# The first group of a mixture of experts prepared in the slots of the attention stage before it

**Profile.** The page is one execution under the profiler, slowest core; times in us unless marked ns, Lnnn a source line. Parts: engine busy times, 40 slices in busy tenths (PEclk is TensorE's granted clock), DMA queues, the critical chain, the costliest instruction groups (busy, mean ns, idle before and its releaser), DMA issues.

```text
span 975.6 us, 18078 instructions
## 1 busy us (share of the span) xinstructions
PE 902.7 (93%) x7536; PEld 668.0 (68%) x7536; DVE 446.3 (46%) x1362; ACT 346.8 (36%) x636; POOL 214.2 (22%) x227
## 2 busy tenths in 40 slices
PE   5989989989999989999988999995899999999995
PEld 5868767856566535787767778873567767677673
DVE  4675667545442432656554555663221520522313
ACT  0254556623333121555543444442213122222211
POOL 7252354360002000333243433421000000000000
PEclk9999989999999957999999999997799999999998
DMA  9560000000000000000000000000000000000000
GB/s 289 169 232 15 1 2 1 2 1 1 0 1 1 1 0 1 2 1 2 2 1 1 2 2 2 1 2 1 1 1 1 17 1 1 17 1 1 17 1 16
DMA packets 8557, 19.75 MB, mean 20 GB/s; under 512 B 3026, under 2 KB 5969, under 8 KB 8222
## 3 DMA queue, kind: packets, MB, share of 16 engines
q1 hardware_dynamic: 6258, 16.77, 5.2%
q0 software_dynamic: 1088, 1.09, 0.5%
q10 hardware_dynamic: 1132, 0.76, 0.3%
HBM read 17.20 MB, written 1.55 MB: 19 GB/s over the span
## 4 chain that ended last, share of the span: by engine, by line
PE 55%; issue 33%; DVE 7%; ACT 3%; POOL 1%; POOLq 0%; DVEq 0%; ACTq 0%
PE bank L1682 6%; PE bank L1527 4%; PE bank L1263 4%; PE bank L1445 3%; PE bank L1457 3%; PE bank L1619 3%; PE bank L1542 3%; PE bank L1607 2%; PE bank L1657 2%; PE bank L1342 2%; PE bank L1633 2%; PE bank L1677 2%; PE bank L1664 1%; PE bank L1266 1%; PE bank L1331 1%
## 5 line engine op out<-in xcount | busy, mean ns | idle before, releaser
L1493 PEld LDWEIGHTS bank<-w_m,work 128*126 128x126 f32 x768 | 124.2, 188 | 9.7 <-issue 9.7
L1485 PE MATMUL bank<-xt,w_m 64*128 64x504 f32 x576 | 129.3, 598 | 0.0
L1493 PE MATMUL bank<-w_m,work 128*126 128x192 f32 x768 | 129.3, 328 | 0.0
L1249 ACT ACTIVATE work<-bank,w_mb 128x504 f32<-128x504 f32 x96 | 60.0, 677 | 193.4 <-PE bank L1485 193.4
L1485 PEld LDWEIGHTS bank<-xt,w_m 64*128 64x128 f32 x576 | 55.0, 190 | 61.8 <-issue 61.8
L980 DVE SCALAR_TENSOR_TENSOR work<-bank,pe_,work 126x192 f32<-126x192 f32 x64 | 23.7, 413 | 152.2 <-PE bank L1493 152.1
L407 POOL TENSOR_TENSOR rstd<-var,halves 126x4 f32<-126x4 f32 x4 | 4.0, 1007 | 282.2 <-DVE var L442 282.2
L305 POOL TENSOR_TENSOR zstd<-zvar,halves 126x12 f32<-126x12 f32 x16 | 36.6, 2286 | 97.5 <-DVE zvar L926 97.5
L299 POOL TENSOR_SCALAR_AFFINE_SELECT work<-work 126x1512 f32<-126x1512 f32 x16 | 24.5, 1529 | 122.6 <-ACT work L1184 122.6
L1184 ACT ACTIVATE work<-bank 126x1512 f32<-126x1512 f32 x32 | 45.8, 1430 | 11.6 <-PE bank L1619 11.6
L1263 PE MATMUL bank<-p_sb,work 128*128 128x196 f32 x192 | 37.4, 346 | 9.8 <-DVE work L486 9.8
(11 more groups left out here) (277 smaller groups left out, 1718.7 us busy)
## 6 DMA issues: line engine op xcount, KB each, us to landing
w_m<-m_w SPq DMA_DIRECT2D x2, 2304.0 KB, 20.7
work<-tokw SPq DMA_DIRECT2D x3, 960.0 KB, 10.4
p_sb<-p SPq DMA_DIRECT2D x3, 768.0 KB, 17.2
out<-stream SPq DMA_DIRECT2D x4, 378.0 KB
w_f<-f_w SPq DMA_DIRECT2D x2, 576.0 KB
vec<-vecs SPq DMA_DIRECT2D x1, 850.5 KB
p_sb<-p SPq DMA_DIRECT2D x3, 256.0 KB, 11.5
w_x<-x_w SPq DMA_DIRECT2D x2, 384.0 KB
```

The lines of the kernel that those rows point to most:

```text
L1249: nc.scalar.activation(hid[:, f, :], bank[:, 2 + 4 * (pair % 2) + f % 2, 0:GT], ACT.Relu, bias=w_mb1[:, e, f:f + 1]).then_inc(S("n_hid"), 1)
L1485: ins = mm(bank[:, 2 + 4 * (pair % 2) + h, 0:GT], w[rows, c, p, :], xt3[rows, c, :], start=(c == 0), stop=(c == NH - 1))
L1493: ins = mm(bank[0:T, 4 + t // 2, t % 2 * D:(t % 2 + 1) * D], hid[:, f, t * T:(t + 1) * T], w[:, f, :], start=(f == 0), stop=(f == FC - 1))
```

**Old kernel.**

| | before |
|---|---|
| time, median of 3 runs | 982.58 us (980.79 to 992.41) |
| time of the profiled execution | 977.34 us |
| its span in the profile | 975.6 us |
| mean granted TensorE clock | 0.959 |
| TensorE busy with matmuls | 902.7 us (93%) |
| VectorE busy | 446.3 us (46%) |
| ScalarE busy | 346.8 us (36%) |
| GpSimd busy | 214.2 us (22%) |

**Computes.**

```python
def _L1_ffn_ref(src, frac, Wq, bq, ..., W1, b1, W2, b2):
    ...                                   # standard attention over z-scored logits, 12 heads of 16
    x = _layernorm(src + attn, ln1_g, ln1_b)
    gate_scores = jax.nn.softmax(x @ Wg.T + bg, axis=-1)
    top2_val, top2_idx = jax.lax.top_k(gate_scores, 2)
    combine = (jax.nn.one_hot(top2_idx, E, dtype=x.dtype) * top2_val[..., None]).sum(axis=-2)
    h = jax.nn.relu(jnp.einsum('btd,edf->ebtf', x, W1) + b1[:, None, None, :])
    y = jnp.einsum('ebtf,efd->ebtd', h, W2) + b2[:, None, None, :]
    ff = jnp.einsum('ebtd,bte->btd', y, combine)
    return _layernorm(x + ff, ln2_g, ln2_b)

def reference(...):
    h = _L0_tok_ref(...)                  # 49 image tokens for each of 16 batches
    h = jnp.concatenate([h, _L0_txt_ref(...)], axis=1)      # and 77 text tokens: 126, of 192 channels
    h = h + _L0_attn_ref(_layernorm(h), ...)
    h = h + _L0_ffn_ref(_layernorm(h), ...)
    h = h + _L1_attn_ref(_layernorm(h), ...)
    h = h + _L1_ffn_ref(_layernorm(h), ...)
    return h
```

**Change tried.** Group 0 of the mixture is prepared in slots of the standard attention. The deviations are worked out for four batches at a time, after slots 5, 9, 13 and 17, with GpSimd's power after slots 6, 10 and 14 and after the stage. VectorE normalises and scales the rows of group 0 after slot 9 and writes the doubled rows after slots 10 and 11, into a tile `pairs` of its own, in `fbuf`. TensorE transposes them after slots 14 and 15, into banks 4 and 7, and ScalarE copies them there. After slot 16 come the gate products and the first hidden pair of expert 0; the second pair waits for the last sum of the attention. The diff, cut to its core:

```diff
--- before.py
+++ after.py
@@ -130,6 +130,7 @@
         acc = work[0:T, FC * GT:FC * GT + G * D].rearrange("p (t d) -> p t d", t=G)
         twice = work[0:T, FC * GT + G * D:FC * GT + 3 * G * D].rearrange("p (t c r d) -> p t c r d", t=G, c=NH, r=2)
         xt3 = sb("xt3", [128, NH, GT])
+        pairs = fbuf[0:T, 0:2 * G * D].rearrange("p (t c r d) -> p t c r d", t=G, c=NH, r=2)
 
 
         st = sb("st", [T, B, 6])
@@ -250,6 +251,9 @@
         def out_bank(k, t):
             return (0 if k == NG - 1 else 4) + t // 2
 
+        def mixture_bank(g, t):
+            return (4, 7)[t % 2] if g == 0 else t % 2
+
         def inside(k):
 
             return not isinstance(k, int) or 0 <= k < B
@@ -401,7 +405,9 @@
                     inverse_deviation(T, G, s - G - 2)
                     pool.wait_ge(S("rstd_ready"), rs[0])
                 standard_slot(s - LEAD)
-            inverse_deviation(T, B)
+                if s - LEAD in (6, 10, 14):
+                    inverse_deviation(T, G, s - LEAD - 6)
+            inverse_deviation(T, G, B - G)
             with pool.Fori(0, NG) as g:
                 pool.wait_ge(S("m_var"), g + 1)
                 nc.gpsimd.tensor_tensor(rstd[:, 0:G], var[:, 0:G], halves[:, 0, 0:G], ALU.pow).then_inc(S("m_rstd"), 1)
@@ -645,8 +651,8 @@
             def gelu_gain():
                 done(nc.vector.tensor_tensor(xs[:], xs[:], vec[:, V_L2G, :].unsqueeze(1).to_broadcast([T, G, D]), ALU.mult))
 
-            def doubled(shift, r):
-                nc.vector.tensor_tensor(twice[:, :, :, r, :], xs[:].rearrange("p t (c d) -> p t c d", d=HK),
+            def doubled(shift, r, dst=twice):
+                nc.vector.tensor_tensor(dst[:, :, :, r, :], xs[:].rearrange("p t (c d) -> p t c d", d=HK),
                                         vec[:, shift, :].rearrange("p (c d) -> p c d", d=HK).unsqueeze(1).to_broadcast([T, G, NH, HK]),
                                         ALU.add).then_inc(S("n_xs"), 1)
 
@@ -739,16 +745,19 @@
                                                   ALU.subtract, ALU.mult)
                 ins.then_inc(S("x_xs"), 1)
 
-            def doubled_tokens(g, scale, shift):
-
+            def mixture_rows(g):
+
+                dve.wait_ge(S("rstd_ready"), ready[g])
                 dve.wait_ge(S("n_xs"), 2 * (NG + g))
                 for t in range(G):
                     ins = normalise(xs[:, t, :], x1[:, 4 * g + t, :], T, 4 * g + t)
                 done(ins)
-                done(nc.vector.tensor_tensor(xs[:], xs[:], vec[:, scale, :].unsqueeze(1).to_broadcast([T, G, D]), ALU.mult))
+                done(nc.vector.tensor_tensor(xs[:], xs[:], vec[:, V_N1G, :].unsqueeze(1).to_broadcast([T, G, D]), ALU.mult))
+
+            def mixture_pairs(g, r):
+
                 dve.wait_ge(S("n_xtmm"), G * (NG + g))
-                doubled(shift, 0)
-                doubled(shift, 1)
+                doubled(V_N1B, r, pairs)
...
@@ -956,16 +965,22 @@
                 if inside(s - 2):
                     count_attended("g", s - 2)
 
+            ready = []
             for s in range(FILL, B + 2 + LEAD):
                 causal_slot(s)
                 if s >= G + 1 and (s - 1) % G == 0 and inside(s - G - 1):
                     stats[0] += G
                     deviations(T, G, 1e-5, s - G - 1)
-                standard_slot(s - LEAD)
+                q = s - LEAD
+                standard_slot(q)
+                if q in (5, 9, 13, 17):
+                    stats[0] += G
+                    ready.append(deviations(T, G, 1e-5, q - 5))
+                if q == 9:
+                    mixture_rows(0)
+                if q in (10, 11):
+                    mixture_pairs(0, q - 10)
             dve.wait_ge(S("g_sum"), B)
-
-
-            counted_norms()
...
-                    start = twice[:, t, :, 0, :] if e == 0 else acc[:, t, :].rearrange("p (c d) -> p c d", d=HK)
+                    start = pairs[:, t, :, 0, :] if e == 0 else acc[:, t, :].rearrange("p (c d) -> p c d", d=HK)
...
-                    doubled_tokens(g + 1, V_N1G, V_N1B)
+                    mixture_rows(g + 1)
+                    mixture_pairs(g + 1, 0)
+                    mixture_pairs(g + 1, 1)
...
-            doubled_tokens(0, V_N1G, V_N1B)
...
@@ -1112,11 +1128,11 @@
             for s in range(-4, B):
                 kernel_slot(s)
 
-            def doubled_tokens(g):
-
-                for t in range(G):
+            def doubled_tokens(g, ts=range(G)):
+
+                for t in ts:
                     act.wait_ge(S("n_xtmm"), B + G * g + t + 1)
-                    nc.scalar.copy(xt3[:, :, t * T:(t + 1) * T], bank[:, t % 2, 0:NH * T].rearrange("p (c t) -> p c t", c=NH)).then_inc(S("n_xt"), 1)
+                    nc.scalar.copy(xt3[:, :, t * T:(t + 1) * T], bank[:, mixture_bank(g, t), 0:NH * T].rearrange("p (c t) -> p c t", c=NH)).then_inc(S("n_xt"), 1)
 
@@ -1229,28 +1245,35 @@
                 if inside(s + 1):
                     take_shifted("g", s + 1)
 
+            def expert_hidden(g, e, f):
+                pair = FP * (E1 * g + e) + f // 2
+                act.wait_ge(S("n_hmm"), FP * NG + pair + 1)
+                nc.scalar.activation(hid[:, f, :], bank[:, 2 + 4 * (pair % 2) + f % 2, 0:GT], ACT.Relu, bias=w_mb1[:, e, f:f + 1]).then_inc(S("n_hid"), 1)
+
             nc.scalar.activation(spare[:], ident[0:1, 0:1], ACT.Gelu)
             act.wait_ge(S("weights_in"), 16 * NW)
             for s in range(NG + 1):
                 network_slot(s)
             for s in range(FILL, B + 2 + LEAD):
                 causal_slot(s)
-                standard_slot(s - LEAD)
-
+                q = s - LEAD
+                standard_slot(q)
+                if q in (14, 15):
+                    doubled_tokens(0, (2 * q - 28, 2 * q - 27))
+                if q == 16:
+                    expert_hidden(0, 0, 0)
+                    expert_hidden(0, 0, 1)
 
             def mixture_slot(g):
                 for e in range(E1):
                     if e == 1:
                         act.wait_ge(S("m_lg"), g + 1)
                         nc.scalar.activation(lg[:, :, 0:E1], lg[:, :, 0:E1], ACT.Exp).then_inc(S("m_exp"), 1)
-                    for f in range(FC):
-                        pair = FP * (E1 * g + e) + f // 2
-                        act.wait_ge(S("n_hmm"), FP * NG + pair + 1)
-                        nc.scalar.activation(hid[:, f, :], bank[:, 2 + 4 * (pair % 2) + f % 2, 0:GT], ACT.Relu, bias=w_mb1[:, e, f:f + 1]).then_inc(S("n_hid"), 1)
+                    for f in range(2 if E1 * g + e == 0 else 0, FC):
+                        expert_hidden(g, e, f)
                 if g + 1 < NG:
                     doubled_tokens(g + 1)
 
-            doubled_tokens(0)
             for g in range(NG):
                 mixture_slot(g)
 
@@ -1473,8 +1496,19 @@
                     if t >= 2:
                         pe.wait_ge(S("n_xt"), B + G * g + t - 1)
                     for c in range(NH):
-                        ins = nc.tensor.transpose(bank[:, t % 2, c * T:(c + 1) * T], twice[:, t, c, :, :].rearrange("p r d -> p (r d)"), ident[0:T, 0:T])
+                        ins = nc.tensor.transpose(bank[:, mixture_bank(g, t), c * T:(c + 1) * T], pairs[:, t, c, :, :].rearrange("p r d -> p (r d)"), ident[0:T, 0:T])
                     ins.then_inc(S("n_xtmm"), 1)
+
+            def gates(g):
+                pe.wait_ge(S("n_xt"), B + G * g + G)
+                for r in range(G // 2):
+                    for c in range(NH):
+                        for h in range(2):
+                            rows = slice(HK * h, HK * h + HK)
+                            t = 2 * r + h
+                            ins = mm(bank[0:T, h, r * E1:(r + 1) * E1], xt3[rows, c, t * T:(t + 1) * T], w_gate[rows, c, :],
+                                     start=(c == 0), stop=(c == NH - 1))
+                ins.then_inc(S("m_logits"), 1)
 
             def hidden_pair(w, p, pair):
 
@@ -1789,26 +1823,28 @@
             pe.wait_ge(S("tail_ready"), 2)
             for s in range(FILL, B + 2 + LEAD):
                 causal_slot(s)
-                standard_slot(s - LEAD)
-
+                q = s - LEAD
+                standard_slot(q)
+                if q in (14, 15):
+                    pe.wait_ge(S("g_prod"), B)
+                    doubled_tokens(0, (2 * q - 28, 2 * q - 27))
+                if q == 16:
+                    pe.wait_ge(S("late_in"), 16 * len(late))
+                    gates(0)
+                    hidden_pair(w_m1[:, 0], 0, 0)
 
             def mixture_slot(g):
-                pe.wait_ge(S("n_xt"), B + G * g + G)
-                for r in range(G // 2):
-                    for c in range(NH):
-                        for h in range(2):
-                            rows = slice(HK * h, HK * h + HK)
-                            t = 2 * r + h
-                            ins = mm(bank[0:T, h, r * E1:(r + 1) * E1], xt3[rows, c, t * T:(t + 1) * T], w_gate[rows, c, :],
```

(10 more changed lines are left out.)

**After the run.** Faster: a run takes 1.1% less time than it did.

The changed kernel takes 971.94 us (median of 20 runs, 966.7 to 983.33) against 981.95 us before (20 runs, 978.02 to 992.5). The ratio is 0.9893, 95% interval 0.9867 to 0.9919: 10.5 us off 981.95, between 8.0 and 13.1. Ratios compare undisturbed runs only and so can differ a little from the ratio of the medians.

A forecast was written before the change was run, and what follows sets the result against it. TensorE was taken as the bound, waiting on a serial chain between attention and mixture: 12.2 to 17 us off, 4.4 given back, leaving 8 to 12.5, centre 11 off 982.6; predicted 971 us, range 965 to 978.

The forecast's parts named there:

- The gain at the boundary: Between attention's last projection and the second hidden pair: pair starts at 680.1 or 684.9 instead of 697.1, 12.2 to 17 us off.
- what is given back: Inside the attention's slots, where TensorE has almost no idle time: the inserted work costs together 4.4 us.
- The gates and the first pair: Before the last projection after the change: 3.9 us at full clock, 7.8 at half.
- the slot before the last projection: TensorE leaves it at 674.6 us, after the 0.45 us wait before the projection; no gain counted there.
- the burst of rows: In the normalising slot: VectorE gets about 3.4 us against a 1.02 us wait, so about 2.4 reach TensorE.
- the deviations after slot 13: Deviations of a later slot in the attention: may cost TensorE 0.8 us, an estimate less the wait filled.
- the transposes: Moved into attention slots: may cost 1.2 us, estimated from half of 2.95 less the waits they fill.
- The first pair before the projection: At the attention's end: pair and projection both counted before the second pair; no separate size for their order.
- The rival: it is the clock: At the boundary, half clock was priced with the chain, as second pair at 680.1 or 684.9 us; no separate chance.
- The way to be slower: VectorE's insertions stall slots fully, some 10 us, clock low through gates: about 986 us; over 2% slower had chance 0.02.

**Why the prediction was right.**

**The main cause in the two traces is the serial chain between the attention's last sum and the mixture's first products, for which TensorE no longer waits.** Before, its last projection started at 675.03 us and the transposes of group 0 at 685.91, behind the statistics, a power on GpSimd of 2.90 us, the normalising, the gain and the doubling; TensorE stood idle for 9.23 us of that. After, group 0 is ready by then, its gates and first pair stand before the projection, and the second pair starts 1.36 us after the projection starts, instead of 22.1 us. These rows, the first three of the kernel before and the last of the changed one, are what the sum below is counted from (start, length, engine, line, operation, [idle before]):

```profile
670.23 1.49 PE L1657 MATMUL bank<-work,vpad 126*32 126x126 f32 x24 [0.54 <-DVE x L881]
...
678.72 2.90 POOL L280 TENSOR_TENSOR rstd<-var,halves 126x16 f32<-126x16 f32 x1 [19.22 <-DVE var L442]
...
697.15 1.25 ACT L1249 ACTIVATE work<-bank,w_mb 128x504 f32<-128x504 f32 x2 [7.78 <-PE bank L1485]
```

```profile
677.39 0.85 PE L1691 MATMUL bank<-work,vpad 126*32 126x126 f32 x24 [0.54 <-DVE x L890]
```

From the attention's last values product to the second pair TensorE needed 26.92 us before (670.23 to 697.15, where ScalarE's first activation marks the end of the first pair) and 10.17 after (677.39 to 687.56). Of the 16.75 us between them, 9.5 are the way behind the projection (10.88 to the transposes, now 1.36 to the second pair), 8.8 of them idle time, 3.5 the transposes with their handover, which now stand in earlier slots, 2.0 the gates and the first pair (7.73 and 5.75) and 1.7 the slot's own work. The last two are the higher clock, but for a wait of 0.45 us before the projection that the gates now fill.

**At the medians the chain is a part of the gain, and a higher clock goes with the rest.** With only VectorE's and GpSimd's part moved, the path from the projection to the second pair was 9.2 us shorter, yet the kernel took 976.2 us, 0.9961 (0.9933 to 0.9989) of the kernel before: about 3.8 us. With the transposes and gates in the slots as well it took 971.5 (0.9906, 0.9871 to 0.9940), with the whole change 971.9 (0.9893, 0.9867 to 0.9919), so TensorE's part brings another 4 to 7 us. Read at one mean clock, the times say something else: at 0.955 to 0.957 the span is 978.7 us in the kernel before (median of 18 runs), 975.1 in the changed one (5 runs) and 974.5 with only VectorE's and GpSimd's part moved (4 runs). At the same mean clock the change is thus worth 3 to 4 us, and moving TensorE's part nothing more that shows. If the 9.2 us of half clock that the kernel before spends waiting are counted as free, at 0.37 us each (below), it is some 7. The rest of the 10.5 us, 3.5 to 7, goes with the clock (an estimate from these figures). What in the change raises the clock is not shown.

**The gain at the boundary, forecast as 12.2 to 17 us before what is given back.** Measured from the stage's first values product, the second pair starts 144.7 us later instead of 157.0: 12.3 less, net. With the 4.4 us given back that is 16.7 gross, near the forecast's upper end, which was meant for full clock throughout. The gates and the first pair did not run so: they took 5.75 us, midway between the 3.9 and 7.8 of the forecast. What made up for it is a term that the forecast had at nothing: the slot before the last projection ran at full clock too, and the gates started 3.06 us after its values product, where the forecast left the 4.35 of before (670.23 to 674.6). In one execution of a variant whose clock never fell there (the same kernel, with the deviations of batches 8 to 11 worked out later) the net was 16.1 us (140.9), 0.6 of it a stall less, and above the 12.6 that the forecast had as its most. The measured net of 12.3 lies within the forecast's 7.8 to 12.6, whose middle is 10.2; the forecast took 11, and 982.6 less 11 is 971.6, where it says 971. Measured: 971.94. That it was met so closely owes something to errors that cancel. The two profiled executions differ by 9.3 us in span instead of 12.3, since the one after came to the stage 2.8 us later, by work that the change doesn't touch; the ratio of all runs gives 10.5.

**What is given back, forecast as 4.4 us.** The last values product comes 4.4 us later than before on the stage's own scale (134.51 instead of 130.11 us after the first). Of it the burst of rows took 1.78 (forecast 2.4), the deviations after slot 13 took 0.63 (forecast 0.8), and the transposes 2.07 less 0.10 (forecast 1.2). The sum was right because two errors cancelled. The transposes came out dearer than forecast because their first half met a half clock, at which the whole of its slot ran: in the variant at full clock that half lengthened its step by 0.65 us, from 5.82 to 6.47, and the second by nothing, so at full clock the forecast's 1.2 would have been too much. TensorE's timeline after shows them:

```profile
664.25 0.85 PE L1691 MATMUL bank<-work,vpad 126*32 126x126 f32 x24 [1.20 <-DVE x L890]
...
668.85 1.47 PE L1499 MATMUL bank<-ident,fbuf 126*128 126x126 f32 x6
...
670.11 1.49 PE L1711 MATMUL bank<-w_g,ot 96*126 96x192 f32 x4
...
675.31 0.81 PE L1499 MATMUL bank<-ident,fbuf 126*128 126x126 f32 x6
```

The first six transposes (668.85) took 1.47 us and the projection behind them (670.11) 1.49, at half clock; the second six (675.31) took 0.81 and filled a wait. The step over the first was 7.89 us instead of 5.82. The burst was oversized: it took 3.1 us instead of 3.4, and a part of it vanished in a second wait of VectorE, 0.28 us, ahead of a sum in the same slot. With the burst spread over slots the step was 9.40 us again, and with the deviations of slot 13 moved away the step of 7.51 was 6.88 again.

**The first pair before the projection.** The forecast counted both at that place and gave the order no value of its own. With the pair behind the projection the kernel took 971.49 us, and in two traces whose last slots ran at half clock the way from the last values product to the second pair was 13.35 us with the pair behind and 13.63 with it in front, the latter at full clock for its last 1.2 us. The order is worth nothing that these runs can show; at one clock the pair in front may even cost up to 0.9 us.

**The rival: it is the clock.** The forecast priced chain and clock together, as a range between full and half clock. In the kernel before, its wait filled with six or nine unread products of 504 columns so that the clock was back at full near 681 us, the time did not move measurably (ratio 1.0015 and 1.0039, medians of the clock 0.959 and 0.961 instead of 0.955), since the rows still came 10.8 us after the projection started. So a higher clock in the wait alone does not make the gain, and half clock in which TensorE is idle costs nothing. A clock at full from the transposes to the second pair, with the chain left whole, was not reached. The clock does scale the time where TensorE works: of the runs of the changed kernel, one with a span of 965.0 us (clock 0.969) and one of 976.2 us (0.954) differ by 11.2 us, and by 30.0 us of half clock (twice the missing share of the clock times the span: 59.8 and 89.8), so 1 us of half clock costs about 0.37 us. The median clock went from 0.955 in 21 runs of the kernel before to 0.962, some 14 us less half clock. A first suspicion, that the deviations after slot 13 bring the clock down early, fell: without them in that slot the kernel with only VectorE's and GpSimd's part moved took 976.6 us, with them 976.2.

**The way to be slower**, VectorE's pieces stalling every slot by their full length, did not come about: after slots 5, 10 and 11 the step stayed at 9.40 us, because pieces of 0.94 to 0.98 us fit into VectorE's wait of 1.02 us. Its other half, a low clock through the gates, came in single executions: with the first pair behind the projection, one at half clock from 671 to 701 us took 982.70.

**What to carry to other kernels.**

Where one stage hands over to the next through one short chain on the other engines, prepare the next stage's first tile inside the last slots of the stage before, as soon as its own inputs are final: the gain is the wait of the bounding engine, here 9.2 us between its projection and the transposes, less what the pieces add beyond the waits of the engine that does them. Read the times at one mean clock as well as by their medians: the 10.5 us of the medians are 3 to 4 there. Cut that engine's pieces to the length of its wait per slot (0.94 us was free, 3.1 us cost 1.78), and count what is put on the bounding engine at the clock that it really has there.

**What was not expected of the hardware.**

- **Where the clock falls differs between executions and kernels by more than their work does.** Counted from the first values product, it fell at 129 us in the three traces whose group 0 is prepared behind the stage, and in the seven with the rows early at 121 in four, at 126 in two, and not at all in one. Where it fell at 121, TensorE had waited 1.2 us at most at a time in the last 20 us; with only VectorE's and GpSimd's part moved, it had been busy for 3.49 of 5 us just before (655 to 660 us, mean clock 0.94). The Trainium skill, "TensorE: Matmul & The Clock Gate", section "A second HAM failure mode: psum-queue depth-cycling", tells of a kernel whose clock goes back and forth because TensorE idles briefly between its groups of matmuls; the traces here agree in so far as the clock fell and came back twice at the boundary of the changed kernel, among waits of 0.4 to 1.2 us. That these waits are the reason no run here shows.
- **The same work ahead of the change came out up to 11.6 us apart.** The first values product of the stage started between 538.45 and 550.01 us in ten executions whose programs do the same work until then. The two slowest of them started it at 549.78 and 550.01, but so did one of the faster at 549.67, which took 971.11 us in all. Among nineteen further runs of the kernel before, three took 969.9 us with a clock of 0.971, less than the changed kernel takes at its median clock of 0.962, and these three count in the 1.0039 of the kernel with nine filling products, whose median (979.06) is below that of the kernel before beside it (982.08). A difference of two spans says little here; one counted from a point inside the stage says more, if the clock of the stretch is read beside it.
- **Filling a wait does not keep the clock.** With nine unread products in the wait of the kernel before, the clock was at full in 685 to 690 us (1.00, TensorE busy for 3.93 of 5 us) and fell again in the next 5 us, in which TensorE was busy throughout (5.00 of 5 us, clock 0.56).
